# Decoder layer on one core: feed-forward orders of four engines, turned values in two parts, q/k and v through two banks in turn

## What was changed

Query and key of tiles 2 to 5 get a wait and a copy of their own, apart from value; the weighted values of sequences 2 and 3 are turned in two parts in two units, with the projection one unit later; one copy on ACT goes ahead of two layer norms; and in the feed-forward some work of PE, ACT and POOL is put in another order. DVE's program stays as it was.

```diff
...
                 qkv_piece(t, dst, E, 3 * E).then_inc(s_qkv, 1)
 
             def qkv_tile(t):
-                qkv_piece(t, p_y[:, 0:BANK], 0, BANK)
+                if t > 2:
+                    pe.wait_ge(s_qk_sb, t - 2)
+                qkv_piece(t, p_y[:, 0:BANK], 0, BANK).then_inc(s_qk_mm, 1)
+                if t > 2:
+                    pe.wait_ge(s_qkv_sb, t)
                 qkv_piece(t, p_y[:, BANK:3 * E], BANK, 3 * E).then_inc(s_qkv, 1)
 
             def query_key(t):
...
 
             def sum_state(i):
                 if i == 0:
+                    pe.wait_ge(s_qk_sb, 4)
                     pe.wait_ge(s_qkv_sb, 6)
                 if i == DS:
                     pe.wait_ge(s_yz, 1)
...
                                           qkv[:, tt, 2 * E + e * P:2 * E + (e + 1) * P], ident[:])
                 mm.then_inc(s_ot, 1)
 
-            def turn_o(l):
+            def turn_o(l, tiles=(0, 1)):
                 pe.wait_ge(s_pv, l)
-                for tt in range(2):
+                for tt in tiles:
                     for e in range(2):
                         for m in range(l + 1):
                             mm = pe.matmul(p_x[:, e * 2 * P + tt * P:e * 2 * P + (tt + 1) * P],
                                            prod[:, VSLOT[l] + m, tt * E + e * P:tt * E + (e + 1) * P], ident[:],
                                            start=(m == 0), stop=(m == l))
-                mm.then_inc(s_ot, 1)
+                if tiles[-1] == 1:
+                    mm.then_inc(s_ot, 1)
 
             def out_proj(l):
                 pe.wait_ge(s_ot_sb, l + 1)
...
                     pe.wait_ge(s_soft, 2)
                     qkv_tile(2)
                 if j == 1:
-                    pe.wait_ge(s_qkv_sb, 3)
                     qkv_tile(3)
                 if j == 2:
-                    pe.wait_ge(s_qkv_sb, 4)
                     pe.wait_ge(s_xt1, 16)
                     qkv_tile(4)
                 if j == 3:
-                    pe.wait_ge(s_qkv_sb, 5)
                     qkv_tile(5)
                     turn_values()
                 if j == 4:
...
                     value(7)
                 if j == 17:
                     pe.wait_ge(s_qkp_sb, 4)
-                    turn_o(2)
+                    turn_o(2, (0,))
                 if j == 18:
+                    turn_o(2, (1,))
+                if j == 19:
                     out_proj(2)
                 if j == 20:
                     pe.wait_ge(s_yz, 1)
...
                     d_u(1)
                 if j == 26:
                     pe.wait_ge(s_x2, 2)
-                    turn_o(3)
+                    turn_o(3, (0,))
                 if j == 27:
+                    turn_o(3, (1,))
+                if j == 28:
                     out_proj(3)
                 if j == 30:
                     pe.wait_ge(s_res1, 4)
...
             pe.wait_ge(s_gate, 3)
             gate_mm(3)
             down(0)
+            for p in (2, 3):
+                turn_x(p, p_t[:, (p - 2) * E:(p - 1) * E])
             pe.wait_ge(s_hid, 3)
             up_mm(3)
-            for p in (2, 3):
-                turn_x(p, p_t[:, (p - 2) * E:(p - 1) * E])
             pe.wait_ge(s_x2, 4)
             turn(1)
             pe.wait_ge(s_gate, 4)
...
             pe.wait_ge(s_hid, 4)
             up_mm(4)
             down(1)
+            pe.wait_ge(s_gate, 5)
+            gate_mm(5)
             turn(2)
-            for t in range(5, NT):
+            pe.wait_ge(s_hid, 5)
+            up_mm(5)
+            down(2)
+            turn(3)
+            for t in range(6, NT):
                 gate_up(t)
+                down(t - 3)
                 turn(t - 2)
-                down(t - 3)
             turn(NT - 2)
             down(NT - 3)
             turn_last(0)
...
                 act.activation(qkv[:, t, E:3 * E], src, ACT.Copy).then_inc(s_qkv_sb, 1)
 
             def qkv_out(t):
+                act.wait_ge(s_qk_mm, t - 1)
+                act.activation(qkv[:, t, 0:BANK], p_y[:, 0:BANK], ACT.Copy).then_inc(s_qk_sb, 1)
                 act.wait_ge(s_qkv, t + 1)
-                act.activation(qkv[:, t, :], p_y[:, 0:3 * E], ACT.Copy).then_inc(s_qkv_sb, 1)
+                act.activation(qkv[:, t, BANK:3 * E], p_y[:, BANK:3 * E], ACT.Copy).then_inc(s_qkv_sb, 1)
 
             def query_key_out(t):
                 act.wait_ge(s_qkp, 2 * (t - 6) + 1)
...
                 if i == 13:
                     probs(2)
                 if i == 14:
+                    query_key_out(6)
                     standardise1(0)
                     standardise1(1)
-                    query_key_out(6)
                 if i == 15:
                     value_out(6)
                     z_gates(0)
...
                     value_out(7)
                 if i in (16, 17, 18):
                     weight_round(i - 16)
-                if i == 18:
+                if i == 19:
                     o_out(2)
                 if i in (19, 20, 25):
                     weight_out((19, 20, 25).index(i))
...
                 if i == 26:
                     token_scale(0, 4)
                     ffn_scales(0, 4)
-                if i == 27:
+                if i == 28:
                     o_out(3)
-                if i == 28:
                     rounded(0)
                     rounded(1)
                 if i == 30:
...
                     stats(x1, 3, 4)
                 if i == 31:
                     x_out(0, p_x)
-                    standardise1(3)
 
             def gates(t):
                 k = t % 2
...
                 act.activation(hqt[:, 1, 4 * q:4 * q + 4, :].rearrange("p j t -> p (j t)"),
                                p_t[:, cols(1 - q)].bitcast(BF16)[:, 4 * q * P:4 * (q + 1) * P], ACT.Copy).then_inc(s_hqt, 1)
 
+            gates(0)
+            standardise1(3)
             z_gates(1)
-            gates(0)
             gates(1)
             scaled(0)
             gates(2)
             turned(0)
-            gates(3)
             standardise2(2)
             standardise2(3)
             rounded(2)
             rounded(3)
             scaled(1)
+            gates(3)
             x_out(1, p_t[:, cols(0)])
             turned(1)
             act.wait_ge(s_gscale, 2)
             gates(4)
             scaled(2)
+            scaled(3)
+            gates(5)
             turned(2)
-            scaled(3)
-            for t in range(5, NT + 1):
+            scaled(4)
+            turned(3)
+            for t in range(6, NT + 1):
                 if t < NT:
                     gates(t)
                 scaled(t - 1)
...
             for i in range(UNITS):
                 times_c(i)
                 if i == 1:
+                    pool.wait_ge(s_qk_sb, 2)
                     pool.wait_ge(s_qkv_sb, 4)
                     query_keys(1, 0, 2, 0)
                 if i == 4:
...
                     shares(1)
                     weighted(flat(VSLOT[1], 2), 1, 0, 2).then_inc(s_pv, 1)
                 if i == 8:
+                    pool.wait_ge(s_qk_sb, 4)
                     pool.wait_ge(s_qkv_sb, 6)
                     query_keys(2, 0, 2, 2)
                 if i == 9:
...
             pool.wait_ge(s_wq, 3)
             for t in range(NT + 3):
                 if t < NT:
-                    out_scale(t)
                     if t == 1:
                         root(3, 4, 2, nmr2, s_nmr)
                         root(4, 6, 2, nmr2, s_nmr)
+                    out_scale(t)
+                    if t == 1:
                         x_ints(2)
                         x_ints(3)
                     if t < NT - 1:
```

More of the change, by code:

```diff
@@ L172, in build @@
             sem, ["s_gm", "s_um", "s_gate", "s_hid", "s_ffn", "s_hs", "s_hi", "s_hr", "s_qf", "s_hq", "s_hqtp", "s_hqt"])
-        s_hq_dve, s_split, s_tsum, s_nmean, s_ssq = map(sem, ["s_hq_dve", "s_split", "s_tsum", "s_nmean", "s_ssq"])
+        s_hq_dve, s_split, s_tsum, s_nmean, s_ssq, s_qk_mm, s_qk_sb = map(
+            sem, ["s_hq_dve", "s_split", "s_tsum", "s_nmean", "s_ssq", "s_qk_mm", "s_qk_sb"])
         s_down, s_os, s_res3, s_bn, s_rstd3, s_fin, s_fin_dve = map(
```

## What the kernel has to compute

```python
# block 1: causal attention over the axis of length 4, 16 heads of 16, for each of 256 columns
q, k, v = split(x @ weight_qkv.T, 3)
attn = softmax(where(causal, (q * 16 ** -0.5) . k, -inf))
x = layernorm(x + (attn @ v) @ weight_out.T)

# block 2: selective state-space scan over ctx, gated with x
u = silu(conv(in_proj_w @ ctx) + conv_b)
dt_lo, Bm, Cm = split(x_proj_w @ u)
delta = softplus(dt_proj_w @ dt_lo + dt_proj_b)
state = state * exp(delta * A) + delta * u * Bm      # step by step
y = sum over the 16 states of state * Cm, + D * u
x = layernorm(x + (y * silu(x)).T)

# block 3: feed-forward, 1024 wide, with weights rounded to -1, 0, 1 and rows rounded to 8 bits
gate = silu(qlinear(x, w_gate)); up = qlinear(x, w_up)
x = layernorm(x + qlinear(gate * up, w_down))
```

## The kernel as it stood

| | before |
|---|---|
| time, median of 3 runs (lowest, highest) | 211.54 us (209.97, 213.77) |
| profiled execution: time, span | 211.47 us, 209.8 us |
| mean granted TensorE clock | 0.955 |
| busy share PE, DVE, ACT, POOL | 75%, 84%, 71%, 65% |
| chain that ended last, by engine | DVE 33%, PE 22%, ACT 20%, issue 12%, POOL 12% |

### Profiler output for the unedited kernel

The page is one execution under the profiler, slowest core; times in us unless marked ns, Lnnn a source line. Parts: engine busy times, 40 slices in busy tenths (PEclk is TensorE's granted clock), DMA queues, the critical chain, the costliest instruction groups (busy, mean ns, idle before and its releaser), DMA issues.

```text
span 209.8 us, 2036 instructions
## 1 busy us (share of the span) xinstructions
PE 158.2 (75%) x600; PEld 81.9 (39%) x600; DVE 177.1 (84%) x208; ACT 149.5 (71%) x224; POOL 135.7 (65%) x130
## 2 busy tenths in 40 slices
PE   8867788999998496988976665797869823949670
PEld 7312344443365143445531221773424411626350
DVE  1598898979999999897999999769976948769984
ACT  6698986378999236999994867438875356768760
POOL 7000089557799788979999899916990154039943
PEclk9999999999999969999997999699999995799998
DMA  5999351222222111221111212121000000000112
GB/s 141 352 432 417 87 167 62 55 100 50 73 79 55 50 50 52 69 84 50 50 50 50 93 57 50 70 84 49 2 0 2 0 0 0 3 0 25 50 41 84
DMA packets 7977, 16.70 MB, mean 80 GB/s; under 512 B 1016, under 2 KB 2304, under 8 KB 7456
## 3 DMA queue, kind: packets, MB, share of 16 engines
q1 hardware_dynamic: 7968, 16.59, 23.4%
HBM read 15.47 MB, written 1.11 MB: 79 GB/s over the span
## 4 chain that ended last, share of the span: by engine, by line
DVE 33%; PE 22%; ACT 20%; issue 12%; POOL 12%; POOLq 0%; DVEq 0%; ACTq 0%
DVE state L1104 13%; POOL cs L913 6%; PE p_y L315 5%; DVE p_b L1096 5%; ACT decay L629 4%; PE p_y L250 4%; ACT wraw L650 3%; PE p_g L335 3%; DVE cs L1247 2%; DVE hmax L1252 2%; DVE delta L1072 2%; PE p_b L239 2%; PE p_g L344 2%; ACT x L660 2%; ACT qkv L567 2%
## 5 line engine op out<-in xcount | busy, mean ns | idle before, releaser
L913 POOL TENSOR_TENSOR cs<-state,c_ring 128x1024 f32<-128x1024 f32 (+1 forms) x32 | 74.7, 2338 | 39.9 <-DMA c_ring<-bc_dram 22.0
L1104 DVE TENSOR_TENSOR_SCAN state<-decay,p_b 128x1024 f32<-128x1024 f32 x32 | 72.8, 2279 | 0.6 <-ACT decay L629 0.5
L315 PE MATMUL p_y<-cs,ident 128*128 128x512 f32 x128 | 62.3, 612 | 0.2 <-ACT qkv L567 0.2
L1096 DVE TENSOR_TENSOR p_b<-du,p_g 128x1024 f32<-128x1024 f32 x32 | 39.1, 1223 | 10.4 <-PE p_g L297 9.7
L629 ACT ACTIVATE decay<-delta,a_neg 128x510 f32<-128x510 f32 x64 | 42.4, 711 | 4.0 <-DVE state L1104 3.9
L315 PEld LDWEIGHTS p_y<-cs,ident 128*128 128x128 f32 x128 | 24.6, 194 | 20.7 <-issue 18.0
L297 PE MATMUL p_g<-bc,sel 96*128 96x512 bf16 x32 | 12.3, 385 | 13.6 <-DVE p_b L1096 12.6
L376 PE MATMUL p_b<-wq,qkv 128*128 128x512 bf16 x32 | 9.1, 410 | 7.6 <-DVE cs L1247 7.6
L1017 POOL TENSOR_SCALAR wraw<-state 128x1024 bf16<-128x1024 f32 x7 | 7.3, 1043 | 10.5 <-ACT state L814 10.5
L1247 DVE TENSOR_TENSOR cs<-u,p_b 128x1024 f32<-128x1024 f32 x8 | 9.8, 1220 | 5.1 <-ACT u L805 3.1
L805 ACT ACTIVATE u<-p_g,gscale 128x1024 f32<-128x1024 f32 x8 | 8.9, 1109 | 5.7 <-PE p_g L369 5.7
(11 more groups left out here) (176 smaller groups left out, 278.6 us busy)
## 6 DMA issues: line engine op xcount, KB each, us to landing
c_ring<-bc_dram SPq DMA_DIRECT2D x32, 256.0 KB, 3.0
xt_sb<-xt SPq DMA_DIRECT2D x2, 512.0 KB, 6.9
x_sb<-x SPq DMA_DIRECT2D x1, 1024.0 KB, 8.4
wraw<-wgate SPq DMA_DIRECT2D x1, 1024.0 KB, 10.4
wraw<-wup SPq DMA_DIRECT2D x1, 1024.0 KB, 12.2
wraw<-wdown SPq DMA_DIRECT2D x1, 1024.0 KB, 14.0
out<-decay SPq DMA_DIRECT2D x8, 128.0 KB, 1.9
wqkv_sb<-wqkv SPq DMA_DIRECT2D x1, 768.0 KB, 6.2
```

The source lines that it names most:

```text
L315: mm = pe.matmul(p_y[:, cols(h)], ident[:], cs[:, i % CSLOTS, cols(h)], start=(n == 0), stop=(n == DS - 1))
L913: pool.tensor_tensor(cs[:, k, 0:n * BANK].rearrange("p (h t) -> p h t", h=n), state[:, b, 0:n * BANK].rearrange("p (h t) -> p h t", h=n), ...
L1096: dve.tensor_tensor(inj(i).rearrange("p (h t) -> p h t", h=HALF), du[:, :, cols(i // DS)], p_r.unsqueeze(1).to_broadcast([P, HALF, BANK]), ...
L1104: dve.tensor_tensor_scan(state[:, i % STATES, :], decay[:, i % 2].rearrange("p h b s -> p (h b s)"), inj(i), 0.0, ALU.mult, ALU.add).then_ ...
```

## Expected

DVE was taken to set the pace through the scan, and a chain through all four engines behind it. Five terms (2.2, 1.8, 2.4, 2.4 and 2.4 us) summed to 11.2 us, giving 200.3 us, between 197 and 204.5.

## Measured

The kernel now needs 5.5% less time.

The changed kernel took 199.37 us (median of 4 runs, 198.82 to 200.5) against 211.3 us, a ratio of 0.9451 with a 95% interval of 0.9407 to 0.9495. It is faster by 11.9 us, or 5.5%. The profiled execution took 200.5 us at a span of 198.5 us; it is the slowest of the four.

The account below looks back on a forecast made before the run.

Parts of the forecast that it names:

- q, k and v through two banks: Start of the scan: copies of tiles 3 to 5, three times 0.82 us, hide behind the products; about 2.2 us.
- the small gains there: Around sequence 2: small gains, set against POOL and ACT being nearly full there; no size of their own in the sum.
- Values of sequence 3 in two parts: Turning sequence 3: DVE's 3.54 us wait shrinks, though the second half holds up the next row; about 1.8 us stay.
- First gate read before another block's norm: Behind the scan: reading the gate products first starts the last sums earlier; 2.4 of 3.9 us count.
- Roots before the row's scale on POOL: Second layer norm: moments ready at 166.74, POOL waits until 169.10 for a row's scale; norm first saves 2.4 us.
- Order of the tiles: Feed-forward: earlier turning and new ACT order mostly fill DVE waits of 1.74 and 1.38 us before tiles 4, 5; about 2.4 us.
- The other side that was named: Later projections stall DVE twice by about 2 us, and late reading of tile 3's gate cancels the rest; about 212 us.

## Afterwards

### Why the prediction was right

The prediction said 200.3 us by a sum of five terms, 11.2 us in all; the kernel took 199.37 us, 11.9 us less than before. The main cause is that DVE, whose own program and work are unchanged, no longer waits behind pieces that other engines did in a poor order or in one long go. Six parts of the change each took away such a wait, and the gains added up: 1.60, 1.38, 1.61, 2.61, 2.42 and 1.92 us between equal instructions of the two traces, 11.54 us by the last tile, of which the tail took back 0.24.

**q, k and v through two banks: forecast 2.2 us, measured 1.60.** The kernel with one copy for all three took 201.42 us, a ratio of 0.9544 to the kernel before where the changed kernel has 0.9451; from DVE's first row of B to its ninth it lost 2.16 us against the changed kernel, of which 0.36 us arose while its clock had fallen. The prediction counted three copies of 0.82 us nearly whole. What could go was DVE's waiting: ahead of its fourth to seventh row it waited 2.38 us in all before and 0.78 us after, 1.60 us less. Here is the longest of these waits in DVE's timeline before, and what is left of it after, where PE has other products in front of that row:

```profile
42.64 1.23 DVE L1096 TENSOR_TENSOR p_b<-du,p_g 128x1024 f32<-128x1024 f32 x1 [1.09 <-PE p_g L297]
```

```profile
41.04 1.23 DVE L1117 TENSOR_TENSOR p_b<-du,p_g 128x1024 f32<-128x1024 f32 x1 [0.47 <-PE p_g L302]
```

The copy of q and k now runs at 34.05 us, inside products that end at 34.88. The Trainium skill, "PSUM — Partial Sum Buffer", in its summary of rules, says that PSUM may be read while matmuls run if these go to a different bank; the trace agrees, with that overlap.

**Sequence 2: put at nothing, measured 1.38 us.** The prediction set the small gains there against ACT and POOL, which it called nearly full. That step failed. With ACT's copy of q and k behind the norms and the turning in one piece put back, DVE lost the same 1.38 us between units 14 and 27, behind waits for PE of 0.57, 0.39 and 1.20 us. The first of these belongs to a fallen clock; against a kernel with the new order and a like clock the loss is 0.90 us (55.21 and 54.31 us for the stretch), so the part is worth 0.9 to 1.4 us. POOL's products by C in that stretch moved with DVE (1.38 us later at its start, 2.75 us at its end); they did not hold it. The chain of the changed kernel runs through POOL there, yet DVE is as full: between units 14 and 27 it is idle for 2.05 of 53.83 us, and was for 3.45 of 55.21 before. The loss is shown for the stretch; no time shows it at the end.

**Values of sequence 3 in two parts: forecast 1.8 us, measured 1.61 at the last scan.** In the unit itself the halves save 1.80 us where the clock fell and 1.79 us where it stayed full (6.95 to 5.15 us, and 5.30 to 3.51). The time alone, 200.64 us with the piece whole, doesn't tell this apart. The mechanism was right; what the prediction didn't know is that 1.6 us of the 3.54 us of waiting that it read came from a fall of TensorE's clock during the turning; with the piece whole and the clock full DVE waited 1.90 us.

**First gate read before another block's norm: forecast 2.4 us, measured 2.61.** With the late order alone put back the kernel took 201.91 us (ratio 0.9571). ACT stood 1.62 us in front of a norm whose input wasn't there, and PE 2.44 us behind ACT. The prediction took 2.4 of 3.9 us during which the gate products lay unread, because the last sums also need the last products by C. The number came near by luck, for those products did not hold the sums. In the kernel before PE stood 2.44 us for ACT's reading of the first gate, ahead of the second gate products; in the changed kernel PE goes through the same work without a wait, and that is the gain but for 0.17 us. PE's timeline before, then PE's and POOL's after:

```profile
157.74 1.04 PE L369 MATMUL p_g<-wq,qkv 128*128 128x512 bf16 x4 [2.44 <-ACT u L805]
```

```profile
150.55 1.03 PE L376 MATMUL p_g<-wq,qkv 128*128 128x512 bf16 x4
151.41 3.60 PE L321 MATMUL p_y<-cs,ident 128*128 128x512 f32 x8
```

```profile
148.56 4.04 POOL L931 TENSOR_TENSOR cs<-state,c_ring 128x1024 f32<-128x1024 f32 x2
```

POOL's last two products by C end at 152.60 us, ahead of 153.13, where PE, after the first four of the eight sums, comes to the last of them.

**Roots before the row's scale on POOL: forecast 2.4 us, measured 2.42.** With the scale first again, POOL stood 5.00 us in front of it, and the norm's roots, ready to run, stood behind: 2.42 us lost by the third tile. The mechanism and the size were as forecast. The Trainium skill, "PSUM — Partial Sum Buffer", in the section on engine and sequencer instructions, says that GpSimd's queue is strictly first in, first out; the trace agrees: the roots, which don't need the scale, started 0.14 us after its start (161.77 and 161.91 us).

**Order of the tiles: forecast 2.4 us, measured 1.92.** With the old order of the feed-forward's tiles put back on PE and ACT, DVE waited 1.66 and 1.38 us ahead of tiles 4 and 5 and lost 1.98 us. The tokens turned ahead of tile 3's up products let ACT copy them at 168.01 us instead of 170.79 with the old order (DVE itself is 1.03 us later there by then), and the next gates follow. A wait of 0.79 us ahead of tile 4 is left, for ACT's rounding of tile 2, so the term could not come in whole.

The five terms brought 10.16 us and not 11.2; the part left out, 1.38 us, made up for that. That the sum came so close is thus partly luck. The other side that was named, later projections that stall DVE by about 2 us in both places, showed up as a wait of DVE of 0.48 us behind the projection of sequence 2, and 0.03 us behind that of sequence 3.

What stays open: the time alone, by intervals that don't touch, shows only the first gate's part (0.9522 to 0.962 with it put back, 0.9407 to 0.9495 for the changed kernel); for the two banks the intervals just overlap (from 0.9486), for sequence 3, the roots and the tiles they overlap widely, and for sequence 2 there is no interval. For these parts the cause is shown by equal instructions of the traces, in the stretch of each.

### What to carry to other kernels

When every engine runs its own list in order, look in the trace for an instruction that waits while the one behind it has all it needs; what a swap can bring is the distance from the time that the second is ready to the time that it starts, less what its followers wait for anyway. Such gains add up only if the engine that sets the pace had nothing else to wait for, so compare equal instructions of the pacing engine at several points, and not only the ends. An engine that looks full in shares, and that the chain runs through, need not be a limit: put a wait back inside the stretch, see whether the other engines move along, and hold the granted clock of the two traces side by side before reading the difference.

### What the runs showed of the hardware

TensorE's granted clock fell in the middle of the same piece of work in some executions and not in others. Ahead of the turning of sequence 3, PE had waited 2.27 to 2.31 us for POOL in the profiled execution of each of the eight kernels. In five of them (the kernel before, the changed one, and those with one copy of q, k and v, with sequence 2 as before and with the old order of the tiles) the clock fell to half (1.2 of 2.4 GHz) during the first 16 turnings; in three (the piece whole, the late gate, the row's scale first) it stayed at 1.00. Sixteen turnings took 3.62 us with the fall and 2.02 us without, and DVE paid 1.6 us for it. With ACT reading the first gate late again it fell to 0.50 from 152 to 154 us, behind a wait of PE of 2.44 us, and the last sums took 5.14 us instead of 3.60, while behind the same wait of 2.44 us in the kernel before they took 3.60 us. So a difference of 1 to 2 us between two profiled executions of this kernel can be the clock's alone.
